# A depthwise stage moved to 32-column TensorE products, with shifted rows fetched through DRAM and 32x32 transposes on VectorE

**Profile.** One profiled execution on the slowest core, in us unless ns is written; L12 is line 12 of the kernel. 1 busy time (PEld: TensorE's weight loads), 2 busy tenths in 40 slices (PEclk: granted clock), 3 DMA queues, 4 the chain that ended last, 5 costly groups with the idle time before them and its releaser, 6 DMA issues. The chain is left out here.

```text
span 319.8 us, 4036 instructions
## 1 busy us (share of the span) xinstructions
PE 268.7 (84%) x970; PEld 163.6 (51%) x970; DVE 271.2 (85%) x354; ACT 217.5 (68%) x547; POOL 209.5 (66%) x181
## 2 busy tenths in 40 slices
PE   0009959999999899999998999999899999986831
PEld 0004323457666666666655676656467656643331
DVE  0397866799989999949999988999998999998981
ACT  1878995451134663878978686977859876867970
POOL 9120121555578566786998687899978969964552
PEclk9999987999999999999999999999999999999955
DMA  7999990000000100120201021610101035121196
GB/s 277 363 411 410 409 363 3 0 0 2 0 0 1 66 3 0 66 67 0 68 1 66 0 68 67 246 50 33 66 0 66 1 122 205 66 68 66 67 359 232
DMA packets 18529, 34.80 MB, mean 109 GB/s; under 512 B 1232, under 2 KB 10192, under 8 KB 18512
## 3 DMA queue, kind: packets, MB, share of 16 engines
q1 hardware_dynamic: 17952, 34.08, 28.7%
q10 hardware_dynamic: 560, 0.53, 0.5%
HBM read 17.83 MB, written 16.78 MB: 108 GB/s over the span
## 5 line engine op out<-in xcount | busy, mean ns | idle before, releaser
L850 DVE SCALAR_TENSOR_TENSOR pd<-fpad,gdi,pd 128x1024 f32<-128x1024 f32 x92 | 118.2, 1285 | 9.3 <-ACT yd L578 4.2
L389 POOL TENSOR_TENSOR wdiag<-cst,gw 128x512 fp32r<-128x512 f32 (+1 forms) x72 | 92.7, 1295 | 27.0 <-PE pu L1022 17.9
L397 POOL TENSOR_TENSOR xs<-tmp,xs 128x512 f32 (+1 forms) x56 | 83.2, 1492 | 20.4 <-ACT tmp L543 20.4
L1022 PE MATMUL pv<-hl,wdiag 128*128 128x512 f32 x288 | 85.6, 442 | 1.9 <-POOL wdiag L389 1.8
L1022 PE MATMUL pu<-hl,wdiag 128*128 128x512 f32 x256 | 75.4, 439 | 3.7 <-POOL wdiag L389 3.7
L543 ACT ACTIVATE tmp<-pf,cst 128x512 f32<-128x512 f32 x56 | 38.5, 687 | 51.9 <-PE pf L1043 51.8
L1022 PEld LDWEIGHTS pv<-hl,wdiag 128*128 128x128 f32 x288 | 54.0, 190 | 31.3 <-issue 9.9
L855 DVE SCALAR_TENSOR_TENSOR yd<-fpad,gdi,yd 128x1024 f32<-128x1024 f32 (+1 forms) x36 | 64.6, 1795 | 1.0 <-DVE pd L850 0.5
L561 ACT ACTIVATE fpad<-xs,nwbk 128x256 bf16 (+1 forms) x124 | 61.4, 498 | 1.6 <-POOL xs L397 1.5
L1022 PEld LDWEIGHTS pu<-hl,wdiag 128*128 128x128 f32 x256 | 47.8, 189 | 27.4 <-issue 10.9
L1043 PE MATMUL pf<-uv,cst 128*128 128x512 f32 x128 | 59.8, 592 | 1.2 <-issue 1.2
(11 more groups left out here) (102 smaller groups left out, 224.5 us busy)
## 6 DMA issues: line engine op xcount, KB each, us to landing
xs<-x_dram SPq DMA_DIRECT2D x16, 1024.0 KB, 18.9
out_dram<-xs SPq DMA_DIRECT2D x32, 256.0 KB, 2.3
out_dram<-xs SPq DMA_DIRECT2D x16, 512.0 KB, 3.8
cst<-columns_dram ACTq DMA_DIRECT2D x1, 355.0 KB, 5.0
yd<-wkv_dram SPq DMA_DIRECT2D x1, 256.0 KB, 17.1
yd<-wout_t_dram SPq DMA_DIRECT2D x1, 256.0 KB, 17.4
uv<-cw_t_dram ACTq DMA_DIRECT2D x1, 128.0 KB, 7.8
tm<-taps_dram ACTq DMA_DIRECT2D x1, 37.0 KB, 9.8
```

The source lines that it names most:

```text
L389: pool.tensor_tensor(wdiag[j % 2][:, 0:n * 128].rearrange("p (q m) -> p q m", m=CM), eye.unsqueeze(1).to_broadcast([128, 2 * n, CM]), vals ...
L397: pool.tensor_tensor(dst, tmp[u % 2][:, :], dst, ALU.add).then_inc(s_add, 1)
L850: return dve.scalar_tensor_tensor(out=dst, in0=f, scalar=g, in1=acc1[parts], op0=ALU.mult, op1=ALU.add)
L1022: mm = pe.matmul(dst[:, h * HALF:(h + 1) * HALF], lhs, rhs, start=(q in (0, NA)), stop=(q in (NA - 1, PASSES - 1)))
```

**Old kernel.**

| | us |
|---|---|
| median of 3 runs | 325.99 |
| span of the profiled execution | 319.8 |
| loading x (slices 1 to 6 of the transfer row) | about 48 |
| TensorE busy | 268.7 (84%) |
| VectorE busy | 271.2 (85%) |
| ScalarE busy | 217.5 (68%) |
| GpSimd busy | 209.5 (66%) |

**Task.**

```python
xn  = group_norm(x)                                 # groups of 8 channels, per image
f   = relu(conv_w @ xn + conv_b)                    # 256 -> 64 channels
g   = relu(conv_w @ mean_pixels(xn) + conv_b)       # one value per image and channel
K   = g[:, :, None] * wk + bk                       # 25 taps, and 9 taps with wk2, bk2
gk  = relu(k0 * K + k1 * K.mean(images) + kb)       # kernel of each image and channel
y1  = depthwise 5x5 of f with gk                    # own kernel for each image, channel
y2  = depthwise 3x3, dilation 2, of f with gk2      # its 9 taps lie on 9 of the 25 places
x1  = x + fuse_w @ concat(y1 + adap_bias, y2 + atrous_bias) + fuse_b     # 128 -> 256
out = x1 + (a vector for each 8x8 inner block, from the means of 16x16 windows of norm(x1))
```

**Modification.** Every image now goes through TensorE, and the multiply-adds, the diagonals, `uv`, `fpad` and the split of f are gone.

- **Layout.** ACT stores f into slots with the four row phases (row mod 4) as separate planes of 9 row groups, pitch 34. SP writes each image's 64 channels to DRAM (`fd`, 313 KB) and reads it back as 5 copies per image, one for each horizontal shift: 16 partitions (4 channels x 4 phases) x 16 channel groups x 304 contiguous elements (1216 bytes), each copy shifted by one element. Partition 28*c4 + 7*phase + dx then holds channel c4 of a group, a row phase and a shift. Two such tiles (`fc`) take turns.
- **Weights.** GpSimd works out 16 x 16 values per partition for each image (two products over 112 x 256), ACT spreads them with a relu and a 0/1 mask into 32 columns per group and round (4 activations of 112 x 256).
- **Products.** For each group of 4 channels, 112 rows of K against 32 columns (2 filters x 4 output phases x 4 channels) and 256 pixels, two rounds (r), full float32. Four groups stand in four column tiles, so 32 matmuls per image.
- **Transposes.** VectorE transposes the two halves out of PSUM in 32x32 blocks into `yt`, and once more into `y2`, so that channels lie on partitions and pixels in order. `fuse` is then one dense product per 512 pixels.
- **Rest.** VectorE adds fused sums and x in one instruction per plane (with the sum of the result), and takes 9 block sums per plane in place of ACT's window sums. ACT keeps the squares. GpSimd and VectorE do the chains and inner blocks. Main loop over 16 images, written out. The last f products (batch 3) move behind the first taps. In the prologue `groups(k + 1)` stands behind both halves of batch k's f, ACT's statistics for a batch stand partly behind `store_f` of the batch before, and 26 of ACT's 32 statistics passes stay (3 planes of statistics move to VectorE).

```diff
-            def diagonals(i, m, k, fresh=False):
...
-                pool.tensor_tensor(wdiag[j % 2][:, 0:n * 128].rearrange("p (q m) -> p q m", m=CM),
...
-                def tap1(t, parts=slice(0, 128), dst=acc1):
...
-            def chunk(i, m, k):
...
+            def write_f(n):                                            # SP
+                sp.wait_ge(s_fev, n // 2 + 1)
+                m = 64 * (n % 2)
+                sp.dma_start(bass.AP(fd, n * IMG, [[FCH, CM], [1, FCH]]), slots[n // 2][m:m + 64, :]).then_inc(s_fw[n], 16)
+            def copies(n):
+                sp.wait_ge(s_fw[n], 16)
+                if n >= 2:
+                    sp.wait_ge(s_tap, 2 * (n - 2) + 2)
+                dst = fc[n % 2].rearrange("p (g f) -> p g f", f=PLANE)
+                for dx in range(5):
+                    sp.dma_start(dst[dx:dx + 106:STEP, :, 0:RUN],
+                                 bass.AP(fd, n * IMG + dx, [[PLANE, 16], [4 * FCH, GROUPS], [1, RUN]])
+                                 ).then_inc(s_cp[n % 2], 16)
...
+                if n + 2 < N:
+                    copies(n + 2)
+                if 6 <= n < 14:
+                    whole(n - 6)
...
+            for k in range(1, BATCHES):                                # ACT, prologue
+                x_sums(k, 0)
+                x_sums(k, 1)
+                store_f(2 * k - 2)
+                x_sums(k, 2)
+                if k == BATCHES - 1:
+                    x_sums(k, 3)
+                store_f(2 * k - 1)
...
+            for n in range(1, N):                                      # ACT, main
+                if n + 1 < N:
+                    taps(n + 1)
...
+                squares(n - 1)
+            squares(N - 1)
...
+                dve.transpose(yt[:, h * HALF:(h + 1) * HALF], pt[i % 3][:, :]).then_inc(s_t1, 1)
...
+                src = yt.rearrange("p (s q m) -> p q s m", s=4, m=8)
+                dve.transpose(y2[n % 2], src).then_inc(s_y2, 1)
...
+            for n in range(N):                                         # VectorE, main
+                transpose_half(n, 0)
+                if n >= 2:
+                    block_sums(n - 2, 1)
+                if n >= 1:
+                    add(n - 1, 0)
+                transpose_half(n, 1)
+                order_image(n)
+                if n >= 1:
+                    add(n - 1, 1)
+                    block_sums(n - 1, 0)
...
+            for k in range(BATCHES - 1):                               # TensorE, prologue
+                groups(k)
+                shifts(k)
+                f_pair(2 * k)
+                f_pair(2 * k + 1)
+            groups(3)
...
+                for s in range(2):                                     # taps(n, h)
+                    for r in range(2):
+                        for j in range(4):
+                            g = 8 * h + 4 * s + j
+                            o = g * PLANE + r * PITCH
+                            rhs = fc[n % 2][0:KROWS, o:o + 8 * PITCH].rearrange("p (k w) -> p k w", w=PITCH)[:, :, 0:W]
+                            mm = pe.matmul(pt[i % 3][32 * j:32 * j + 32, 256 * s:256 * s + 256], wgroup(n, g, r), rhs,
+                                           start=(r == 0), stop=(r == 1), tile_position=(0, 32 * j))
...
+            for n in range(N):                                         # TensorE, main
+                taps(n, 0)
+                if n == 0:
+                    f_pair(6)
+                else:
+                    fuse(n - 1, 0)
+                for k, when in ((0, 5), (1, 9), (2, 13), (3, 15)):
+                    if n == when:
+                        group_product(k)
+                    if n == when + 1:
+                        attention(k)
+                taps(n, 1)
+                if n == 0:
+                    f_pair(7)
+                else:
+                    fuse(n - 1, 1)
```

More of the change, by code:

```diff
@@ L53 @@
 BATCHES = N // BATCH
+LO, HI = slice(0, 64), slice(64, 128)
 PITCH = W + 2
[L55 to L78, removed]
+QUADS = 9
+PLANE = QUADS * PITCH
+FCH = 4 * PLANE
+IMG = CM * FCH + 16
+RUN = 8 * PITCH + W
+GROUPS = 16
+STEP = 7
+KROWS = 112
+COPY = GROUPS * PLANE
+WCOL = 2 * 4 * 2
+WIDE = WCOL * 4
+WALL = GROUPS * WIDE
+PALL = GROUPS * WCOL
 WIN = 16
@@ L479, in _ @@
+            sums(4)
+            inner(12)
+            inner(13)
+            window_means(4)
+            pool.wait_ge(s_vev, 5)
+            inner_part(pool, 14, 1).then_inc(s_inner, 1)
         @block.scalar
@@ L1059, in attention, with f_pair @@
[L1059 to L1062 removed]
+            def f_pair(q):
+                k, p = q // 2, q % 2
+                pe.wait_ge(s_wsc, k + 1)
+                if k >= 1:
+                    pe.wait_ge(s_fev, q - 1)
+                for h in range(2):
+                    for c in range(NC2):
+                        for m, parts in enumerate((LO, HI)):
+                            mm = pe.matmul(pf[p][parts, h * HALF:(h + 1) * HALF], wsc[k % 2][:, c, 2 * p + m, :],
+                                           plane(2 * q + m, c)[:, h * HALF:(h + 1) * HALF],
+                                           start=(c == 0), stop=(c == NC2 - 1))
+                mm.then_inc(s_fmm, 1)
@@ L1069, in attention @@
+                        mm = pe.matmul(px[:, 64 + 16 * o:64 + 16 * o + size], at[:, C * c + 128 * o:C * c + 128 * (o + 1)],
+                                       src, start=(c == 0), stop=(c == NC2 - 1))
                 mm.then_inc(s_vec, 1)
-            def slot(chunks, halves, beside=None):
-                for n in range(max(len(chunks), 4)):
-                    if n < len(chunks):
-                        chunk(*chunks[n])
-                    if beside:
-                        beside(n)
-                    if halves and n < 4:
-                        fuse(*halves, n)
@@ new lines @@
+    row = np.arange(128)
+    sel = np.zeros((128, KROWS), np.float32)
+    mask16 = np.zeros((128, GROUPS), np.float32)
+    for ch in range(CM):
+        mask16[ch, ch // 4] = 1.0
+        for p in range(KROWS):
+            if p // STEP // 4 == ch % 4 and p % STEP < 5:
+                sel[ch, p] = 1.0
+    group_mean = (row[:, None] // GROUP == row[None, :] // GROUP).astype(np.float32) / GROUP
+    j, s, v, c4 = row // 32, row // 8 % 4, row // 4 % 2, row % 4
+    order = v * CM + 4 * (4 * s + j) + c4
```

1290 lines of the change are left out of this document (506 added, 784 removed).

**Estimate beforehand.** TensorE and VectorE were taken to bound the old kernel together. Image 0's fusion at 88.9 us, fourteen 8.2 us periods to 203.7, then the end gave span 232.1; with 6.2 around it, 238 us, range 222 to 294.

**Outcome.** The edit saved 29.6% of the run time.

The changed kernel takes 230.59 us (median of 4 runs, 229.42 to 234.63), the kernel before 327.08 us on the same chip: a ratio of 0.704 (95% interval 0.697 to 0.711). The profiled execution has a span of 227.6 us and took 229.42 us.

The account below looks back on a forecast made before the run.

Parts of the forecast that it names:

- Column tiles: TensorE's taps, per image: four column tiles run at once, 3.44 us, plus 0.8 us for four changes between tilings.
- 3.4 to 3.6 named as a sign: Sign for images 2 to 14: TensorE's taps take about 3.4 to 3.6 us per image, four starting together.
- two tiles at a time: Rival on TensorE: strict program order lets only two tiles overlap; taps 6.9 us, period 11.6, 292 us; chance 0.14.
- VectorE: VectorE's work per image: transposes 1.48 and 1.29 us, adds 2 x 1.39, block sums 2 x 0.74; sum 7.0 us.
- ScalarE and GpSimd: Work per image beside TensorE's 7.7 us: ScalarE 4.5 us with activations about 0.46 each, GpSimd 3.1 us.
- Transfers: DMA per image: copies 4.5 us plus store 2.8, 7.3 us, just under TensorE's 7.7; from above 11.8.
- hidden, narrowly: Copies land in 6.9 us, 9.7 with a store ahead; TensorE wants them 10.1 us after issue.
- Transfers set the pace: Rival in the main loop: at twice the time per run the period is 11.8 us, total 288 us; chance 0.07.
- Chains: Group product and attention between TensorE's taps, with waits for ScalarE's squares: 0.5 us an image on average.
- Opening: Prologue: groups(1) at 34.0 us, groups(2) 47.9, groups(3) 63.8, first taps 74.5, image 1 at 87.
- End: After the last adds and block sums: remaining sums, eight GpSimd inner blocks, root, attention and last store, 16.4 us.
- What lies around the span: Time outside the profiled span, taken by the median of the kernel before: 325.99 - 319.8 = 6.2 us.

Follow-up runs that it names:

- second attempt: Changed kernel with only the opening reordered: ScalarE's sums ahead of stores of f that wait for TensorE, two f pairs behind the fourth group product; 221.15 us.

**Why the prediction was right, point by point.**

- **Column tiles.** Taken: four at once, 3.44 us an image, with tile changes 0.8. Measured: two halves of 1.93 and two fusion halves of 1.98 in 7.55 us, so with 6.88 taken for the products the tile changes cost 0.67. (Two halves are 3.86, over the 3.4 to 3.6 named as a sign: a half's 1.93 holds the drain of its last products, which the prediction counted with the changes.) The step that carried the sum held. The argument against *two tiles at a time* also held in substance: products do not start in strict order. The Trainium skill, TensorE: Matmul & The Clock Gate, Part 3, What overlaps and what doesn't, says that they start and end in program order; the ninth instruction at 184.732, before the sixth at 184.942, shows otherwise for the starts in different column tiles. By the 3.07 times of four row tiles in the Trainium skill, TensorE: Matmul & The Clock Gate, Part 3, Measured speedup, the taps would take 4.5 us (an estimate from that page). They took 3.9.
- **VectorE.** Transposes 0.72 and 1.25 us (taken 0.74 and 1.29), the add 1.27 and 0.08 for its sum (1.39), block sums 0.73 (0.74): 6.8 us an image against 7.0. Bounds by an instruction of the same size in PSUM were good here.
- **ScalarE and GpSimd.** Spreading the weights takes 0.73 us each instead of 0.46, so ScalarE needs 5.6 us an image, not 4.5: the one instruction price that was wrong. It stayed hidden behind 7.55 us.
- **Transfers: the mis-sized term.** The prediction took the rate of the stores for the copies, 4.5 us an image, and had 11.8 with a store as its upper bound. They took 6.1. With a store beside them that is 8.7, over TensorE's 7.55, so "hidden, narrowly" is right for images 1 to 7 and wrong from 8 on. The upper bound named a start off by a few bytes; that was not the cause. Of what was tried, a run's length and the partitions written changed its price; what keeps it above 53 ns is not shown. *Transfers set the pace* thus came true in the second half, at 8.41 us and not 11.8, and 0.27 of that is the chains'.
- **Chains.** 0.5 us an image taken; without copies the mean is 7.76, so 0.2. That error pays for the transfers: the mean period is 8.09 against 8.2 predicted, right in sum but from two errors that nearly cancel, and so far by luck.
- **Opening.** Group means at 33.06, 46.87 and 62.67 us against 34.0, 47.9 and 63.8; first taps 72.58 against 74.5; image 1 at 86.33 against 87. Between these two it took 13.75 us against 12.5: the granted clock was 0.72 from 70 to 85 us, and the first half of the taps took 3.64 us instead of 1.93. The causes named, the half of f and the sums of x behind a store, were the right ones: taking both away moved the group means to 49.17.
- **End.** From the last add to the end 15.1 us against 16.4, with the eight inner blocks in the place named.
- **What lies around the span.** 6.2 us were added by the median of before; the profiled execution of after has 1.8, and by the median 3.0. The 6.2 held mostly scatter between executions: in every run on record that gives both, time and span differ by 1.6 to 1.9. Of the 7.7 us by which the sum (238.3) was too long, this is 3.2, the span 4.5.

**What to carry to other kernels.**

Four float32 products of 32 columns ran side by side on TensorE at nearly full gain, and their order made little difference as long as no tile got more than four instructions in a row (two, four and eight in a row were tried; eight cost 80 us). When a DMA writes few partitions, choose which ones: with the same bytes, every seventh partition against every eighth was worth 15 us here, and sixteen adjacent ones cost 67 us more than every seventh. A transfer that is hidden "narrowly" by mean rates should be summed by stages: here it was hidden as long as no stores ran beside it.

**What the runs showed of the hardware.**

- Instructions for another column tile start ahead of up to three waiting ones of the tile in front (starts at 184.726 and 184.732 against 184.942); that each tile holds four is read from this and from the order with four in a row (1.97 us a half).
- A run of 1216 bytes from DRAM to SBUF takes 53 ns at its fastest, and in the mean 76, 96 or 144 ns by the partitions that its transfer writes (every seventh, every eighth, sixteen adjacent), with five transfers in flight. The first of an image's five, while it was alone in flight, ran mostly at 53 ns. That holds on sixteen adjacent partitions too: of image 0, the runs that started in the first 0.4 us took 53 ns in the median, the last four fifths 176 in the mean. So in these rows the partitions cost only while several transfers write at a time; whether these wait for each other at shared ports or for something else was not tried further.
- TensorE's clock fell in the opening after a stretch of small products and short waits, and the next pair of f paid. In the second attempt the same pair that takes 3.65 us at the full level took 5.98; the stretches (columns as above) have the granted clock at 1.00 up to 55.5 us, where TensorE had last been busy 1.70 us of 2.50, then at 0.59 and at 0.50, the lower level of 1.2 GHz, and back at 1.00 from 64 us:

```profile
53.00:55.50 2.50, 1.70 (x16) 1.61 (x14) 1.77 (x10) 1.27 (x2) 0.00 (x0) 1.00 1.08 241
55.50:58.00 2.50, 1.87 (x4) 0.48 (x3) 2.33 (x6) 0.23 (x1) 1.33 (x2) 0.59 1.06 387
58.00:60.00 2.00, 2.00 (x7) 0.70 (x8) 1.28 (x4) 1.05 (x2) 0.87 (x2) 0.50 0.60 240
...
64.00:66.00 2.00, 2.00 (x36) 1.07 (x36) 0.00 (x0) 1.27 (x2) 0.00 (x0) 1.00 0.00 0
```
